# Squares for TensorE first in the second half's statistics, and the last LayerNorm statistics read from PSUM

### What is the reference?

```python
y = irfft(rfft(u, n=2*L) * rfft(K, n=2*L))[..., :L] + D[0] * u   # K: S4 kernel, L = 4096 features
x = layernorm(u + y)                                             # no scale, no bias, eps 1e-5
base  = x @ W.T + b                                              # W is 4096 x 4096
gates = softmax(x @ Wr.T)                                        # 4 experts
proj  = einsum('bsi,eri->bser', x, A)                            # rank 8
mix   = einsum('bse,bseo->bso', gates * 2, einsum('bser,eor->bseo', proj, Bm))
out = layernorm(x + base + mix)                                  # x: 2 x 8192 x 4096 over the 8 cores
```

### Which lines change?

1. In h1 the six squares that TensorE adds are the first six even chunks, made first by ScalarE (scaled by 1/64, the ones product by TensorE), and added in bank 4 instead of bank 7, two at a time between the first FFN matmuls. The twelve for VectorE follow.
2. In h1's convolution VectorE centres h0 in steps 4 to 13 instead of 4 to 15; the last twelve chunks follow behind the convolution instead of the last eight.
3. `chain_mean`, `chain_ex`, `chain_t1` and `chain_t2` stand at other places among the FFN matmuls; `chain_ex` adds in bank 4.
4. In the last column block of pair 1 `bn_stats` reads PSUM, and ScalarE does Ln and Exp before it evicts the block. The step that added the scaled epsilon becomes the bias of Ln, for all blocks, with `v1p` worked out once in `chain_var`.

```diff
-            return list(range(0, NCH, 2)) if h % 2 == 0 else list(range(0, 24, 2))
+            return list(range(0, NCH, 2)) if h % 2 == 0 else [*range(12, NCH, 2), 29, 31]
...
-            return [] if h % 2 == 0 else [24, 26, 28, 29, 30, 31]
+            return [] if h % 2 == 0 else [0, 2, 4, 6, 8, 10]
...
-                V.wait_ge(a_sx, n_x(h, i) + 1)
+                V.wait_ge(a_sx, n_x(h, 6 + i) + 1)
                 k = 12 * (h // 2) + i
                 if i == 0:
-                    V.tensor_copy(acc[1][:, :], x_tile(i)[:, :]).then_inc(v_sx, 1)
+                    V.tensor_copy(acc[1][:, :], x_tile(6 + i)[:, :]).then_inc(v_sx, 1)
                 else:
                     V.wait_ge(v_sx, k)
-                    V.tensor_add(acc[1][:, :], acc[1][:, :], x_tile(i)[:, :]).then_inc(v_sx, 1)
+                    V.tensor_add(acc[1][:, :], acc[1][:, :], x_tile(6 + i)[:, :]).then_inc(v_sx, 1)
...
                 V.tensor_sub(v1e[:, 4 * (h % 2):4 * (h % 2) + 4], cv[:, EX4], cv[:, MSQ]).then_inc(v_var, 1)
+                V.wait_ge(v_var, h + 1)
+                own(V.tensor_scalar_mul(v1p[:, 4 * (h % 2):4 * (h % 2) + 4], v1e[:, 4 * (h % 2):4 * (h % 2) + 4], EPS),
+                    last=False)
                 own(V.tensor_mul(grid(at, 0, (37, 4), (1, 37)), grid(cs37, 0, (0, 4), (1, 37)),
...
             def stats(p, os, tb):
-                V.wait_ge(a_ev, o_count(p, os, tb))
-                V.bn_stats(bnbuf[:, tb * 48 + os * 6:tb * 48 + os * 6 + 6], scr_of(tb, os)).then_inc(v_bn, 1)
+
+                if p == 1 and os == 7:
+                    V.wait_ge(pe_o, o_count(p, os, tb))
+                    src = ps[tb][:, :]
+                else:
+                    V.wait_ge(a_ev, o_count(p, os, tb))
+                    src = scr_of(tb, os)
+                V.bn_stats(bnbuf[:, tb * 48 + os * 6:tb * 48 + os * 6 + 6], src).then_inc(v_bn, 1)
...
                 V.wait_ge(v_bn, o_count(p, 7, tb))
-                own(V.bn_aggr(bnagg[:, 2 * tb:2 * tb + 2], bnbuf[:, tb * 48:(tb + 1) * 48]), last=False)
-                self_done()
-                V.scalar_tensor_tensor(vcol[:, tb:tb + 1], v1e[:, tb:tb + 1], EPS, bnagg[:, 2 * tb + 1:2 * tb + 2],
-                                       OP.mult, OP.add).then_inc(v_l2, 1)
+                V.bn_aggr(bnagg[:, 2 * tb:2 * tb + 2], bnbuf[:, tb * 48:(tb + 1) * 48]).then_inc(v_l2, 1)
...
                                        OP.mult, OP.mult).then_inc(v_nb, 1)
-                V.wait_ge(a_ev, o_count(1, 7, tb))
                 for q in (0, 2):
...
                         add_identity(p, 0)
-                    elif c >= 4:
+                    elif 4 <= c < 14:
                         centre(h0, 2 * (c - 4), 2)
...
                         chain_gates(h0)
-                centre(h0, 24, 4)
-                centre(h0, 28, 4)
+                for i in range(5, 8):
+                    centre(h0, 4 * i, 4)
                 for i in range(12):
...
             def square_x(h, i):
-                it = (squares_d(h) + squares_e(h))[i]
+                it = (squares_e(h) + squares_d(h))[i]
                 S.wait_ge(v_r, 32 * h + (it ^ 1) + 1)
...
                     S.wait_ge(v_sd, n_d(h))
-                elif i < 15:
-                    S.wait_ge(v_sx, 12 * (h // 2) + i - 2)
+                elif i < 9:
+                    S.wait_ge(pe_sx, 6 * (h // 2) + i - 2)
                 else:
-                    S.wait_ge(pe_sx, 6 * (h // 2) + i - 14)
-                S.activation(x_tile(i)[:, :], R[:, rt(h, it)], AF.Square, scale=1.0 if i < 12 else 1.0 / 64).then_inc(a_sx, 1)
+                    S.wait_ge(v_sx, 12 * (h // 2) + i - 8)
+                S.activation(x_tile(i)[:, :], R[:, rt(h, it)], AF.Square, scale=1.0 if i >= 6 else 1.0 / 64).then_inc(a_sx, 1)
...
                 S.wait_ge(pe_ex, h + 1)
-                S.copy(stat[64:96, :], ps[7 if h % 2 else 1][64:96, :]).then_inc(a_st, 1)
+                S.copy(stat[64:96, :], ps[4 if h % 2 else 1][64:96, :]).then_inc(a_st, 1)
...
                 S.wait_ge(v_l2, 8 * p + tb + 1)
-                S.activation(vcol[:, tb:tb + 1], vcol[:, tb:tb + 1], AF.Ln).then_inc(a_l2, 1)
+                S.activation(rs8[:, tb:tb + 1], bnagg[:, 2 * tb + 1:2 * tb + 2], AF.Ln,
+                             bias=v1p[:, tb:tb + 1]).then_inc(a_l2, 1)
                 S.wait_ge(a_l2, 16 * p + 2 * tb + 1)
-                S.activation(rs8[:, tb:tb + 1], vcol[:, tb:tb + 1], AF.Exp, scale=-0.5).then_inc(a_l2, 1)
+                S.activation(rs8[:, tb:tb + 1], rs8[:, tb:tb + 1], AF.Exp, scale=-0.5).then_inc(a_l2, 1)
...
                         square_p(h1, 2 * c - 3)
-                for i in range(4):
+                for i in range(8):
                     square_x(h1, i)
                 chain_stat(h1)
-                for i in range(4, 6):
-                    square_x(h1, i)
                 chain_row(h1)
-                for i in range(6, 8):
+                for i in range(8, 10):
                     square_x(h1, i)
                 chain_mean(h1)
-                for i in range(8, NXS):
+                for i in range(10, NXS):
                     square_x(h1, i)
...
                             S.wait_ge(v_nm, 8 * os + tb + 1)
+                        if p == 1 and os == 7:
+                            ln2_scal(p, tb)
                         S.copy(scr_of(tb, os), ps[tb][:, :]).then_inc(a_ev, 1)
                         if p == 1 and os == 7:
-                            ln2_scal(p, tb)
                             tail(tb)
...
             def chain_ex(h):
-                if h % 2:
-                    T.wait_ge(a_mB, h + 1)
-                elif h:
+                if h == 2:
                     wait_out(0, 7, 1)
                 T.wait_ge(v_ex, h + 1)
-                o = ps[7 if h % 2 else 1][:, :]
+                o = ps[4 if h % 2 else 1][:, :]
                 mm(o, onesb[:, :], hilo(0), h % 2 == 0, False)
...
-                T.wait_ge(a_mB, h + 1)
+                T.wait_ge(v_r, 32 * (h + 1) - 3)
                 for i in range(first, last):
                     T.wait_ge(a_sx, n_x(h, i) + 1)
-                    mm(ps[7][:, :], onesb[:, :], x_tile(i)[:, :], i == 12, False).then_inc(pe_sx, 1)
+                    mm(ps[4][:, :], onesb[:, :], x_tile(i)[:, :], i == 0, False).then_inc(pe_sx, 1)
...
             def chain_t1(h):
+                T.wait_ge(a_mB, h + 1)
                 T.wait_ge(a_st, 2 * h + 2)
...
                 ffn(p, 0, 0, (1, 0))
+                chain_squares(h1, 0, 2)
                 stats(h1, 14)
+                ffn(p, 0, 1, (1, 0))
+                chain_squares(h1, 2, 4)
                 T.wait_ge(v_r, 32 * (h1 + 1))
+                ffn(p, 0, 0, (2, 3))
                 stats(h1, 15)
-                ffn(p, 0, 0, (2, 3))
-                ffn(p, 0, 1, first4)
+                chain_squares(h1, 4, 6)
+                ffn(p, 0, 1, (2, 3))
+                ffn(p, 0, 2, (0, 1))
                 chain_mean(h1)
-                ffn(p, 0, 2, first4)
-                chain_squares(h1, 12, 15)
-                ffn(p, 0, 3, first4)
-                chain_squares(h1, 15, 18)
+                ffn(p, 0, 2, (2, 3))
+                for itg in range(3, 5):
+                    ffn(p, 0, itg, first4)
                 chain_ex(h1)
-                ffn(p, 0, 4, first4)
+                ffn(p, 0, 5, (0, 1, 2))
                 chain_t1(h1)
-                ffn(p, 0, 5, first4)
+                ffn(p, 0, 5, (3,))
                 for itg in range(2):
                     ffn(p, 0, itg, (4, 5, 6))
+                ffn(p, 0, 2, (4,))
                 chain_t2(h1)
-                for itg in range(2, 4):
-                    ffn(p, 0, itg, (4, 5, 6))
+                ffn(p, 0, 2, (5, 6))
+                ffn(p, 0, 3, (4, 5, 6))
                 T.wait_ge(a_aux, h1 + 1)
```

More of the change, by code:

```diff
@@ L104, in build_nc @@
         bnagg = sb("bnagg", [128, 16], F32)
-        v1e, vcol, rs8, nb8 = (ln2c[:, 8 * i:8 * i + 8] for i in range(4))
+        v1e, v1p, rs8, nb8 = (ln2c[:, 8 * i:8 * i + 8] for i in range(4))
         d_small, d_vc, d_e1, d_e2, d_mask, d_tri, d_ones, d_eyeb, d_onesb, d_cat = (
@@ L478, in centre @@
                 if h % 2:
-                    V.wait_ge(a_sx, n_x(h, 1 + max(k for k, i in enumerate(squares_d(h) + squares_e(h)) if i < it + n)))
+                    V.wait_ge(a_sx, n_x(h, 1 + max(k for k, i in enumerate(squares_e(h) + squares_d(h)) if i < it + n)))
                 else:
```

### Where does the old version spend its time?

The page is one execution under the profiler, slowest core; times in us unless marked ns, Lnnn a source line. Parts: engine busy times, 40 slices in busy tenths (PEclk is TensorE's granted clock), DMA queues, the critical chain, the costliest instruction groups (busy, mean ns, idle before and its releaser), DMA issues.

```text
span 1124.7 us, 14144 instructions; the slowest of 8 cores (1119.8 to 1124.7 us)
## 1 busy us (share of the span) xinstructions
PE 1094.3 (97%) x5088; PEld 506.8 (45%) x5088; DVE 341.4 (30%) x651; ACT 228.6 (20%) x441; POOL 162.6 (14%) x227
## 2 busy tenths in 40 slices
PE   7899999999999999999999999999999999999995
PEld 7544344444444444444443434444444444444442
DVE  4689712020202020201059974303030303030343
ACT  2475401010101010101057540101010101010243
POOL 4146010000000000000054601000000000000000
PEclk9999999999999999999999999999999999999998
DMA  8997057545454545455159706977666666665088
GB/s 139 168 171 131 1 72 113 78 69 79 69 79 70 78 72 77 74 76 77 19 85 171 121 1 144 205 130 138 84 130 94 126 100 118 107 112 97 18 294 287
DMA packets 37027, 120.12 MB, mean 107 GB/s; under 512 B 4864, under 2 KB 5984, under 8 KB 34912
## 3 DMA queue, kind: packets, MB, share of 16 engines
q0 software_dynamic: 22192, 84.82, 50.7%
q1 hardware_dynamic: 14768, 34.41, 9.2%
HBM read 170.47 MB, written 33.55 MB: 181 GB/s over the span
## 4 chain that ended last, share of the span: by engine, by line
PE 94%; DVE 2%; issue 1%; ACT 1%; POOL 1%; DMA 0%; SPq 0%; ACTq 0%; DVEq 0%; POOLq 0%
PE ps L792 91%; PE ps L315 2%; DVE acc L460 1%; POOL acc L1041 1%; ACT sqp L672 0%; DMA e_sb<-E 0%; DVE R L482 0%; DVE band L273 0%; PE ps L901 0%; ACT sqp L653 0%; ACT carry L646 0%; PE ps L894 0%; ACT wr L727 0%; ACT aux L712 0%; ACT scr L782 0%
## 5 line engine op out<-in xcount | busy, mean ns | idle before, releaser
L792 PE MATMUL ps<-wr,R 128*128 128x512 bf16 x3136 | 697.4, 380 | 0.0
L792 PEld LDWEIGHTS ps<-wr,R 128*128 128x128 bf16 x3136 | 307.5, 98 | 371.3 <-issue 4.6
L537 DVE BATCH_NORM_STATS2 bnbuf<-scr 128x6 f32<-128x512 bf16 x128 | 88.2, 693 | 613.6 <-ACT scr L782 613.2
L782 ACT CAST scr<-ps 128x512 bf16<-128x512 f32 x128 | 75.0, 586 | 750.2 <-PE ps L792 750.2
L792 PE MATMUL ps<-R 128*128 128x512 bf16 x960 | 215.4, 379 | 0.0
L792 PEld LDWEIGHTS ps<-R 128*128 128x128 bf16 x960 | 93.9, 98 | 113.3
L1017 POOL DMA_DIRECT2D wr<-w x98 | 52.0, 539 | 576.2 <-PE ps L792 573.9
L1041 POOL TENSOR_TENSOR acc<-acc,sqp 128x512 f32<-128x512 f32 x56 | 73.3, 1308 | 49.3 <-ACT sqp L653 47.7
L552 DVE TENSOR_SCALAR R<-scr,bnagg,ln2c 128x512 f32<-128x512 bf16 x64 | 32.5, 542 | 67.2 <-DMA o<-R 66.3
L792 PE MATMUL ps<-R,band0b 128*128 128x512 bf16 x128 | 48.0, 379 | 1.1 <-DVE R L440 0.9
L792 PE MATMUL ps<-auxb,aux 128*128 128x512 bf16 x120 | 45.5, 379 | 0.0
(11 more groups left out here) (175 smaller groups left out, 398.5 us busy)
## 6 DMA issues: line engine op xcount, KB each, us to landing
wr<-w POOLq DMA_DIRECT2D x98, 512.0 KB, 6.3
R<-u POOLq DMA_DIRECT2D x16, 1024.0 KB, 31.5
o<-R SPq DMA_DIRECT2D x64, 256.0 KB, 7.0
R<-w POOLq DMA_DIRECT2D x30, 512.0 KB, 7.3
o<-R SPq DMA_DIRECT2D x20, 512.0 KB, 5.1
o<-wr SPq DMA_DIRECT2D x12, 512.0 KB, 5.2
masks<-levels SPq DMA_DIRECT2D x1, 512.0 KB, 4.6
auxb<-lora_bias POOLq DMA_DIRECT2D x15, 34.0 KB, 6.8
```

The lines of the kernel that those rows point to most:

```text
L537: V.bn_stats(bnbuf[:, tb * 48 + os * 6:tb * 48 + os * 6 + 6], scr_of(tb, os)).then_inc(v_bn, 1)
L782: S.copy(scr_of(tb, os), ps[tb][:, :]).then_inc(a_ev, 1)
L792: return T.matmul(out, lhsT, rhs, start=start, stop=stop)
```

### How long did it take before?

| | |
|---|---|
| median of 3 runs | 1125.73 us (1124.93 to 1125.89) |
| profiled execution | 1125.8 us, span 1124.7 us on its slowest core (cores 1119.8 to 1124.7) |
| TensorE (PE) busy | 1094.3 us, 97% |
| VectorE (DVE) busy | 341.4 us, 30% |
| ScalarE (ACT) busy | 228.6 us, 20% |
| GpSimd (POOL) busy | 162.6 us, 14% |
| chain that ended last | PE 94%, DVE 2%, issue 1%, ACT 1%, POOL 1% |
| FFN matmuls with streamed weights (L792) | 3136, 697.4 us busy |

### What did the forecast say?

It took TensorE (97% busy) to bound the kernel. Two halves losing 1.2 us each (2.4), less 0.8 at the end, gave +1.6 us: 1127.3 us, range 1123.0 to 1129.5.

### Did it help?

The kernel needs nearly the same time, 0.44% more.

The changed kernel takes 1130.81 us (median of 5 runs, 1128.69 to 1131.83) where the kernel before takes 1125.73 us: ratio 1.0044, 95% interval 1.0029 to 1.0059. It is 5.1 us slower, beyond the range that was forecast (to 1129.5). In the profiled execution (1129.14 us) core 7 is the slowest with a span of 1128.1 us; the other seven lie between 1125.2 and 1126.3 us, where those of before lay between 1119.8 and 1124.7.

What follows compares the result with a forecast made beforehand.

Steps and rivals of the forecast that it cites:

- from the gates to the total: Whole kernel: a half loses 1.2 us, two lose 2.4; minus 0.8 at the end gives +1.6 us.
- the loss of two pairs: FFN of both halves: each gains about 0.5 us but loses 1.7 to low clock; 2.4 us lost in all.
- the gain at the end: Last column block: statistics skip the 0.59 us eviction, one VectorE step goes; last normalisation starts about 0.8 us earlier.
- Its one rival: Clock holds through the gates' wait, sum joined a microsecond sooner: about 1122.9 us; no chance of its own given.
- The early squares: Start of each half's FFN: first squares ready about when eight matmuls end, leaving under 0.7 us of waits.
- the waits of 1.75 us a pair: Start of each half's FFN: TensorE waits 1.75 us for ScalarE's squares before the change, 3.5 us in all.
- the low clock behind them: Behind the waits for squares: granted clock 0.66 for 5 us, costing 1.7 us; mostly taken away by early squares.
- the twelve remaining squares: VectorE's squares now come last, eight behind the mean; sum handed over near 669 us, where centring begins at 664 today.
- The forecast wait of 2 to 3 us for the gates: Each half's FFN near 680 us: only 32 matmuls, not 40, between transposes; TensorE waits until about 682.2.
- The low clock behind the gates: Behind the wait for the gates, each half: the 1.7 us of low clock was expected to come back.

### Why was the prediction wrong?

**The main cause.** The changed kernel is 5.1 us slower, and not the 1.6 us that were forecast, mainly because on its slowest core TensorE waits for VectorE to add the identity to a weight tile of the second FFN column block in pair 1 (2.3 us in the profiled execution, with the lower clock behind it). With that addition moved ahead of the output tiles, and nothing else, the kernel is only 1.9 us over before, so the wait and what follows from it cost 3.2 us. The addition stands behind sixteen normalised output tiles of 256 KB, which from the fifth on each need an earlier store to be through; they go out fast until GpSimd's weight loads begin, and then at about 4 us each. The change puts four FFN matmuls fewer between the gates' transposes and the first weight tile that comes free, so the loads begin 6.12 us after VectorE's first output tile and not 7.0 us, and on the cores with full clock the identity came 32.6 to 33.2 us behind the first load, not 26 to 30. That these 0.9 us are what makes the addition late is read from the traces; no run put the four matmuls back alone. That a loss of this lead can do it was shown by delaying VectorE alone by 2.18 us in the kernel before: the lead fell to 4.8 us, TensorE waited up to 11.6 us, and the time rose by 12.2 us.

**The step that failed** is the one from the gates to the total: the forecast adds up the loss of two pairs (2.4 us) and the gain at the end (0.8 us), and puts at nothing, without a reason, what VectorE has to do behind the gates of pair 1 before TensorE needs it again. That term measured 3.2 us. Without it the forecast would have stood: with the identity moved away the kernel was 1.9 us over before, where 1.6 was forecast. Its one rival (the clock holds and the sum comes sooner) did not have the output tiles and the identity either. The trace before had the warning. On its slowest core the identity ended at 719.78 us, 30.8 us behind the first weight load (688.99), with no wait on TensorE. From the trace after, TensorE asks for that tile some 31.3 us behind that load (the identity ended at 723.09 after a wait of 2.3 us; the load was issued at 689.50). So about half a microsecond was to spare.

**What held.** The early squares do take away the waits of 1.75 us a pair (the forecast calls it a half) and the low clock behind them; TensorE waits for squares on no core any more. That the twelve remaining squares, of which eight stand behind the mean, delay the joined sum was right: 669 us was forecast, VectorE handed it over at 670.0, 6 us later than before. The forecast wait of 2 to 3 us for the gates came out at 2.6 us in each pair, with the gates at 682.9 us (forecast 682.2). A wait of 1.3 us for the sum itself was not forecast; with it TensorE waits 3.9 us a pair, where at most 3.7 were forecast (under 0.7 for squares, 2 to 3 for the gates).

**What was mis-sized.** The low clock behind the gates was forecast in both pairs; it came on all cores in pair 0 and on five of eight in pair 1. With the identity moved away, the changed kernel stood 1.9 us over before. The fourth part of the change (the last statistics read from PSUM) brought 1.2 us when it was put alone on the kernel before. So what is left for the two pairs, the new waits and clock less the old ones, is 3.1 us; forecast were 2.4. This figure is found by subtraction and not measured by itself. The gain at the end was forecast at 0.8 us: it is 0.74 in the trace and 1.2 by the medians, with an interval from nothing to 0.17% (1.9 us). That the forecast and the kernel with the identity moved away differ by only 0.3 us (1.6 and 1.9) is in part luck, since these two misses, 0.7 and 0.4 us, go opposite ways.

**Why removing the waits alone did not help.** With TensorE's order filled so that neither sum nor gates are waited for, the kernel took 1128.74 us, 3.5 over before and not 5.1; TensorE then freed its first weight tile earlier, the lead fell to 4.5 us, and every core waited 1.2 to 12.2 us for the identity. The slowest core had the longest of these waits. With that and the identity early, it took 1116.62 us, 8.6 us under the kernel before. The two costs lie one behind the other, so the gain of either is read only with the other gone.

### What carries over to other kernels?

When a change moves one engine, follow what that engine does next up to the next thing that another engine waits for, also across a stage's end. A step that a consumer needs soon does not belong behind stores whose pace hangs on other traffic: moved ahead, it gave 3.2 us itself, and made an edit that alone was worth 1.6 us worth 10.5. A slack of half a microsecond behind such stores is none: here each store that missed the quiet time took some 4 us, and 2.18 us of delay cost 12.2.

### What did the runs show of the hardware?

- A delay of 2.18 us on VectorE grew to 11.5 us at the identity on the slowest core, because it left eight tiles and not eleven ahead of the weight loads: 256 KB stores issued beside the loads (DMA share 1.02 to 1.05) follow each other some 4 us apart, while before the loads take hold eight to eleven tiles pass within 10 us.
- The same wait of 2.6 us, at the same place, lowered the granted clock on all eight cores in pair 0 and on five of eight in pair 1; with the identity moved ahead it did so on seven and on one. So a cost of this kind has to be told core by core. The low clock also helped: the cores that had it gave VectorE a longer lead (7.5 to 7.8 us) and did not wait for the identity. A granted clock of 0.50 over whole stretches is the lower level, 1.2 GHz; values such as 0.66 or 0.70 are stretches that hold both levels: the 0.69 from 682 to 687 us on core 5 of the changed kernel is 0.99 from 681 to 684, 0.50 from 684 to 687 and 0.94 from 687 to 690. The Trainium skill, page "TensorE: Matmul & The Clock Gate", section "What's actually happening", names these two states and no other, and the rows agree (0.50 from 716 to 722 us, 1.00 up to 711 us, in the kernel with TensorE's order filled).
